# Fewer filler matmuls in three gaps of TensorE in a fused attention and feed-forward kernel

### What is the reference?

```python
# block 3, second half (_L0_cond2_ref)
x = x + gate1 * attn_out
x2 = _ln(x) * (1.0 + scale2) + shift2          # the second layer norm
h = gelu(x2 @ ffn_w1 + ffn_b1)
x = x + gate2 * (h @ ffn_w2 + ffn_b2)
# block 4 (_L0_ffn_ref); bitlinear quantises its input by row to 8 bits and its weight to -1, 0, 1
x_norm = rmsnorm(x, norm_weight)
gate, up = jnp.split(bitlinear(x_norm, w_gate_up), 2, axis=-1)
hidden = jnp.square(relu(gate)) * up
return bitlinear(hidden, w_down)
```

### What does the change do?

Three calls of `keep_warm` change: the 6 fillers ahead of the transposes of the second layer norm are left out, the 14 ahead of the transposes of xq become 10, and the 16 ahead of the transposes of hq become 13. Nothing else is touched.

```diff
             ada(2, 2, 4).then_inc(sem("mod_made_gate2"), 1)
 
 
-            keep_warm(6, 7)
             feature_major(2)
             loaded(pe, "in_w_ff1")
...
                 last.then_inc(sem("y4_made"), 1)
-            keep_warm(14, 7)
+            keep_warm(10, 7)
 
 
             pe.wait_ge(sem("xq_made"), 1)
...
                            ).then_inc(sem("gu_made"), 1)
-            keep_warm(16, 7)
+            keep_warm(13, 7)
             pe.wait_ge(sem("zeros_set"), 2)
```

### What does the profiler show before the change?

One profiled execution on the slowest core, in us unless ns is written; L12 is line 12 of the kernel. 1 busy time (PEld: TensorE's weight loads), 2 busy tenths in 40 slices (PEclk: granted clock), 3 DMA queues, 4 the chain that ended last, 5 costly groups with the idle time before them and its releaser, 6 DMA issues.

```text
span 91.4 us, 2067 instructions; the slowest of 8 cores (90.0 to 91.4 us)
## 1 busy us (share of the span) xinstructions
PE 82.1 (90%) x814; PEld 63.4 (69%) x814; DVE 56.7 (62%) x157; ACT 33.2 (36%) x83; POOL 16.5 (18%) x43
## 2 busy tenths in 40 slices
PE   5967989889968989999999999999998999979970
PEld 1545868668956788598599769976893999535340
DVE  0592038633766650376378678997768963786971
ACT  5120377624350225249614630503007586306000
POOL 6586304933000032000000000000000740000000
PEclk9999999999999999999999999999999999999999
DMA  1999999999999999999999999930000000000002
GB/s 35 157 247 302 274 354 354 296 255 394 319 350 335 320 348 323 345 341 299 355 342 342 299 350 334 330 140 14 0 0 0 7 0 0 0 0 0 4 0 57
DMA packets 4043, 18.78 MB, mean 206 GB/s; under 512 B 577, under 2 KB 962, under 8 KB 2754
## 3 DMA queue, kind: packets, MB, share of 16 engines
q1 hardware_dynamic: 3890, 18.59, 63.6%
q10 hardware_dynamic: 144, 0.07, 0.2%
HBM read 18.52 MB, written 0.13 MB: 204 GB/s over the span
## 4 chain that ended last, share of the span: by engine, by line
PE 66%; DVE 16%; DMA 6%; ACT 4%; issue 4%; SPq 1%; DVEq 0%; ACTq 0%
PE ps L327 30%; DMA w_emb<-in_w_emb 6%; PE ps L548 6%; PE ps L596 4%; PE ps L333 4%; PE ps L614 4%; PE ps L537 3%; PE ps L502 2%; PE ps L527 2%; PE ps L417 2%; DVE pT L852 1%; ACT vblk L667 1%; PE ps L557 1%; PE ps L355 1%; PE ps L474 1%
## 5 line engine op out<-in xcount | busy, mean ns | idle before, releaser
L333 PE MATMUL ps<-warm 128*128 128x512 bf16 x48 | 13.0, 416 | 1.1 <-POOL warm L253 1.1
L327 PE MATMUL ps<-xmT,w_qkv_g 128*128 128x128 f32 x112 | 13.4, 277 | 0.0
L327 PEld LDWEIGHTS ps<-xmT,w_qkv_g 128*128 128x128 f32 x112 | 12.8, 192 | 0.0
L333 PEld LDWEIGHTS ps<-warm 128*128 128x128 bf16 x48 | 4.9, 104 | 6.3 <-issue 1.4
L734 ACT ACTIVATE kh<-ps,pack 128x128 f32<-128x128 f32 x16 | 4.6, 369 | 9.1 <-PE ps L327 7.1
L327 PE MATMUL ps<-w_qkv_g,xmT 128*128 128x512 f32 x16 | 7.6, 599 | 0.0
L316 POOL TENSOR_TENSOR xc<-mod,rows 128x256 f32<-128x256 f32 x1 | 1.4, 1433 | 33.2 <-DVE mod L874 33.2
L327 PE MATMUL ps<-ada_w,cond_rep 128*128 128x256 f32 (+1 forms) x28 | 6.2, 357 | 0.0
L548 PE MATMUL ps<-w_out,aT 128*128 128x256 f32 x24 | 5.9, 388 | 0.0
L930 DVE TENSOR_TENSOR qh<-ps,pack 128x512 f32<-128x512 f32 x4 | 2.8, 690 | 4.6 <-PE ps L327 4.6
L548 PEld LDWEIGHTS ps<-w_out,aT 128*128 128x128 f32 x24 | 4.4, 190 | 1.0 <-issue 0.5
(11 more groups left out here) (190 smaller groups left out, 154.5 us busy)
## 6 DMA issues: line engine op xcount, KB each, us to landing
w_qkv_g<-in_w_qkv SPq DMA_DIRECT2D x4, 1536.0 KB, 27.8
w_out<-in_w_out SPq DMA_DIRECT2D x2, 1024.0 KB, 34.5
w_ff<-in_w_ff SPq DMA_DIRECT2D x2, 1024.0 KB, 40.5
ada_w<-in_ada_w SPq DMA_DIRECT2D x3, 512.0 KB, 13.9
wgu<-in_w_gate_up SPq DMA_DIRECT2D x1, 1408.0 KB, 27.1
rows<-in_rows SPq DMA_DIRECT2D x1, 1152.0 KB, 13.1
wdn<-in_w_down SPq DMA_DIRECT2D x1, 768.0 KB, 33.3
w_emb<-in_w_emb SPq DMA_DIRECT2D x2, 256.0 KB, 4.5
```

Source lines behind the costliest of these rows:

```text
L327: last = mm(dst, w, m, start=(k == 0), stop=(k == len(pairs) - 1))
L333: mm(ps[:, b, :], warm[:, :], warm[:, :].unsqueeze(1).broadcast_to([P, 4, P]), start=True, stop=True)
```

### How fast was the old version?

| what | value |
|---|---|
| median of 2 runs | 93.42 us (93.2 to 93.63) |
| the profiled execution's own time | 93.34 us |
| its span on the slowest core, core 5 | 91.4 us |
| spans of the 8 cores | 90.0 to 91.4 us |
| mean granted TensorE clock of the cores | 0.992 to 1.000 of full speed |
| PE busy | 82.1 us (90%), 814 matmuls |
| DVE busy | 56.7 us (62%) |
| fillers, L333, 48 in the whole kernel | 13.0 us of PE |
| share of the chain that ended last | PE 66%, DVE 16%, DMA 6%, ACT 4% |
| granted clock in the 40 slices of the span | full in each |

### Did it help?

The kernel now needs 1.7% more time.

The changed kernel takes 94.88 us (94.32 to 95.44), the kernel before 93.27 us (92.94 to 94.06) on the same chips: a ratio of 1.0173, with a 95% interval of 1.0132 to 1.0214. It is slower by 1.6 us. The profiled execution took 95.14 us, with a span of 93.2 us on its slowest core, core 6.

What follows compares the result with a forecast made beforehand. The prediction took one chain of small steps between TensorE and VectorE to bound the kernel where the change acts; gains of 0, 0.05 to 0.2 and 0 us summed to -0.1 us, 93.42 to 93.3 us, range 92.8 to 94.1.

Steps and rivals of the forecast that it cites:

- The step that failed: Second layer norm's gap: clock stays full through 1.5 us idle, as it did through 1.38 us ahead of the w_emb products.
- The rival: First feed-forward product: clock falls to 1.2 GHz, 3.8 us more, 97.1 us; slower by over 2% had chance 0.09.
- Taking the six fillers out: Second layer norm's gap: VectorE's xmod sets the start of the transposes, so removing the fillers gives 0 us.
- Four fillers less in the first quantisation's gap: Ahead of the transposes of xq: fillers overlap the ready operand, so trimming them gains 0.05 to 0.2 us.
- Three fillers less in the second quantisation's gap: Ahead of the transposes of hq: TensorE already idled 0.27 us waiting for hq, so the gain is 0 us.
- The clock was to hold through the idle stretches of the two later gaps: Gaps ahead of the transposes of xq and hq: idle some 0.7 and 0.9 us, shorter, clock expected to hold.

### Why was the prediction wrong?

**The cause.** The loss is TensorE's clock at the start of the feed forward. Without the six fillers TensorE idles 1.45 us ahead of the transposes of the second layer norm. In 46 of 80 core records (one core in one execution each) the mean granted clock was then low, under 0.985, and in the profiled execution the clock of a low core fell from 2.4 to 1.2 GHz, for about 3.4 us, inside the 32 matmuls of the first feed-forward product. These took 5.43 us where they take 3.81 us on a core whose clock held, a loss of 1.62 us on the chain. The kernel became slower by 1.6 us, 93.27 to 94.88; the 1.62 us lost less 0.15 us gained ahead of the first quantisation's transposes make 1.47 us, within the interval of 1.2 to 2.0 us. With the six fillers left out alone, 14 of 24 records of four cores on another chip were low and the slowest of the four needed 93.05 us instead of 91.1; with only the later gaps thinned, none of 24 was low. In the kernel before none of 28 was.

**The step that failed.** The prediction said: early in the kernel TensorE sat idle for 1.38 us and the clock stayed full, so it will hold across 1.5 us too. It had found one such gap, on one core. After an idle stretch of this length the clock does not always fall: with the same 1.45 us of idle time and the same work behind it, core 6 fell and core 0 held in the same execution. One gap that did no harm bears almost nothing on an event that comes in about half of the cases. Core 5 of the profiled execution with only the six fillers left out had a second early gap of that size (1.33 us, ahead of a product with w_qkv), which also left the clock full; two cases do not tell whether the early gaps are safe or only were lucky. Nor did the prediction allow for the metric. The time is that of the slowest of eight cores: had each core fallen independently with a chance of 46 in 80, the chance that all eight hold would be (34/80)^8 = 0.001, an estimate. In the twelve executions on record at least two cores were always low. A coin flip on each core is all but a certainty for the kernel.

The Trainium skill, in "TensorE: Matmul & The Clock Gate", Part 1, describes a clock gate with two levels, 1.2 and 2.4 GHz, that follows a free-running watch on TensorE's activity, so that the moment of the change differs from run to run of one kernel. The trace agrees with the two levels here: the low stretch stands at 0.50. It fits the shifting moment too: on the five low cores of the changed kernel's profiled execution the fall came 0.6 to 1.2 us behind the start of the product, and which cores are low changes from execution to execution. Two levels are not all that the traces hold: with the six fillers left out alone, core 0 of another chip stood at 0.81 from 38 to 39 us, long before this gap, and at 1.00 from 64 to 72 us.

**The rival was right in kind and too large.** The prediction named the fall of the clock as its strongest way to be slower, but priced it as the whole first product of the feed forward at half speed, 3.8 us more, which gave 97.1 us. The low stretch covered 3.4 us of a product that takes 5.43 us in all, so only 1.62 us were lost. The chance of 0.09 for over 2% slower stood for a fall that every execution on record has on some core. The measured change of 1.7% lies within 2%, which had a chance of 0.89, but that was luck: the forecast meant a clock that holds, and the change stayed under 2% only because the fall cost 1.62 us and not 3.8.

**What held.** Taking the six fillers out was to give no time by itself, since VectorE's xmod released the transposes; on a core whose clock held, the wait only grew from 0.16 to 1.46 us. Four fillers less in the first quantisation's gap were to give 0.05 to 0.2 us; the transposes of its result xq moved from 0.50 to 0.35 us behind the start of VectorE's row for xq, 0.15 us. They were expected some 0.15 us behind the end of that row and come 0.06 us behind it, so the gain was nearer the upper end than that working gives. Three fillers less in the second quantisation's gap were to give nothing, and the wait there only grew from 0.27 to 0.91 us. The clock was to hold through the idle stretches of the two later gaps (0.55 and 0.91 us), and it did, on all eight cores of the changed kernel's profiled execution.

**Sitting in slack does not make the fillers waste.** Six matmuls of 8 columns instead of 512, the same count but 0.29 us of work instead of 1.46, gave 10 of 24 low records and the 5.44 us product again. Three full ones, which leave 0.81 us idle, gave 3 of 36 low records and a time as before (95.75 beside 95.91 us; 91.2 beside 91.1 us for the slowest of the four cores that are counted). So what counts here is how much array time the fillers fill, not how many instructions they are, and half of the six would have been spare, with a small rest of risk that these runs do not pin to this gap.

### What carries over to other kernels?

A filler matmul that lies wholly in slack has no price on the chain, and taking it out has no gain there; its worth is the clock of the dense work behind the gap, so compare the 0 us that it costs with what that work takes at 1.2 GHz. Judge such a risk over all cores and executions, from the span and clock of each, because one gap that left the clock full proves nothing, and with eight cores and the slowest as the metric a chance of about one half on each core becomes near certainty. Where fillers do overlap their successor, trim only that overlap: here 0.15 us on the chain ahead of the transposes of xq, too little to show in the total (95.78 beside 95.91 us with the later gaps alone thinned).

### What did the runs show of the hardware?

- The clock does not fall in the idle time itself. On the low core it was 1.00 through the gap and the transposes (60.0 to 71.2 us), fell during the fully busy product, and was back at 1.00 by its end, while TensorE was busy throughout. Ten cores in the profiled executions fell behind this gap (five with the full change, three with the six fillers left out alone, two with fillers of 8 columns). On each the fall began within the product, 0.05 to 1.2 us behind its start, and the clock stayed low for 3.4 us. The cost is met behind the gap, where nothing waits and nothing looks wrong but the clock and the durations.
- The pace of the matmuls nearly halved, but the length of a single one, which overlaps its neighbours, shows less of it: over the product the median went from 275 to 365 ns, with a longest of 421 ns, while 3.4 us at a clock of 0.50 cost 1.62 us.
- The same gap of 1.45 us brought the clock down on some cores and not on others, in the same execution (5 of 8 in the profiled one).
